# Experts of a mixture in pairs of 64-row half tiles on the two column halves of TensorE

## The diff under test

Each expert now begins on a multiple of 64 rows. 48 half tiles are 24 pairs; the even half tile of a pair is computed with weight columns 0 to 63 of TensorE (output partitions 0 to 63), the odd one with columns 64 to 127. The even half reads its expert's weights from where they are; GpSimd copies those of the odd half to `odd_gu` (three buffers) and `odd_down` (two). The transposes, copies, silu, multiply and transfers stay 128 rows wide, a pair at a time. Buffers of the stage move from `r3` to the free end of `r1`, and the end of the pipeline is rewritten for an even count. Cut to its core:

```diff
-TILES = (TOPK * S - E) // P + E
+ROWS = P // 2
+HALF_TILES = 2 * (((TOPK * S - E) // ROWS + E + 1) // 2)
+TILES = HALF_TILES // 2
...
+        odd_gu = [r3[:, 2048:3072], r3[:, 3072:4096], r1[:, 8192:9216]]
+        odd_down = [r1[:, 9216:9728], r1[:, 9728:10240]]
...
@@ gpsimd, behind the scatter of the rows
+            def odd_expert(j):
+                return pool.value_load(tile_ei[0:1, 2 * j + 1:2 * j + 2], min_val=0, max_val=E - 1)
+
+            def copy_odd_gu(j, e):
+
+                if j == 2:
+                    pool.wait_ge(s_gu, 2 * KC)
+                if j >= 3:
+                    pool.wait_ge(gu_mm, j - 2)
+                nc.gpsimd.tensor_copy(odd_gu[j % 3], wgu_sb[:, bass.ds(e, 1), :].rearrange("p a n -> p (a n)"))\
+                    .then_inc(odd_gu_ready, 1)
+
+            def copy_odd_down(j, e):
+
+                if j >= 2:
+                    pool.wait_ge(dn_mm, j - 1)
+                nc.gpsimd.tensor_copy(odd_down[j % 2], wd_sb[:, bass.ds(e, 1), :].rearrange("p a n -> p (a n)"))\
+                    .then_inc(odd_down_ready, 1)
+
...
+            pool.wait_ge(rows_out, 16 * TOPK * TT)
+            e = [odd_expert(j) for j in range(3)]
+            for j in range(2):
+                copy_odd_gu(j, e[j])
+
+            pool.wait_ge(s_gu, 2 * KC)
+            for j in range(TILES):
+                copy_odd_down(j, e[0])
+                if j + 2 < TILES:
+                    copy_odd_gu(j + 2, e[2])
+                e = e[1:]
+                if j + 3 < TILES:
+                    e.append(odd_expert(j + 3))
...
@@ vector: experts' first rows, the expert of each half tile
-            link(V.tensor_scalar(cnt_i[:, 0, :], total, float(P - 1), None, ALU.add))
-            link(V.tensor_scalar(cnt_i[:, 1, :], cnt_i[:, 0, :], 7, None, ALU.arith_shift_right))
+            link(V.tensor_scalar(cnt_i[:, 0, :], total, float(ROWS - 1), None, ALU.add))
+            link(V.tensor_scalar(cnt_i[:, 1, :], cnt_i[:, 0, :], 6, None, ALU.arith_shift_right))
...
@@ tensor
             def expert_of(j):
-                return pe.value_load(tile_ei[0:1, bass.ds(j, 1)], min_val=0, max_val=E - 1)
+
+                return pe.value_load(tile_ei[0:1, 2 * j:2 * j + 1], min_val=0, max_val=E - 1)
 
             def gate_up(j, b, e, first=False):
                 pe.wait_ge(xT_ready, j + 1)
                 if not first:
                     pe.wait_ge(act_ready, j - 1)
-                w = wgu_sb[:, bass.ds(e, 1), :].rearrange("p a n -> p (a n)")
+                w = (wgu_sb[:, bass.ds(e, 1), :].rearrange("p a n -> p (a n)"), odd_gu[j % 3])
+                pe.wait_ge(odd_gu_ready, j + 1)
                 for k in range(KC):
-                    last = mm(ps[:, 2 + b, 0:2 * I], xT[:, b, k * P:(k + 1) * P],
-                              w[:, k * 2 * I:(k + 1) * 2 * I], k, KC)
+                    for side in range(2):
+                        a = side * ROWS
+                        last = mm(ps[a:a + ROWS, 2 + b, 0:2 * I], xT[:, b, k * P + a:k * P + a + ROWS],
+                                  w[side][:, k * 2 * I:(k + 1) * 2 * I], k, KC)
                 last.then_inc(gu_mm, 1)
...
-                T.matmul(ps[:, 6 + b, :], actT[:, b, :], wd_sb[:, bass.ds(e, 1), :].rearrange("p a n -> p (a n)"),
-                         start=True, stop=True).then_inc(dn_mm, 1)
+                w = (wd_sb[:, bass.ds(e, 1), :].rearrange("p a n -> p (a n)"), odd_down[j % 2])
+                pe.wait_ge(odd_down_ready, j + 1)
+                for side in range(2):
+                    a = side * ROWS
+                    last = T.matmul(ps[a:a + ROWS, 6 + b, :], actT[:, b, a:a + ROWS], w[side],
+                                    start=True, stop=True)
+                last.then_inc(dn_mm, 1)
```

More of the change, by code:

```diff
@@ L46 @@
 LATE = E - TT * D // (KC * 2 * I)
-SHARED_BANKS = (4, 5, 3, 1, 2, 0, 7, 6)
+SHARED_BANKS = (4, 5, 2, 0, 3, 1, 6, 7)
 POOL_TILES = 4
@@ L133, in build @@
         xT = r3[:, 1024:2048].rearrange("p (b n) -> p b n", b=2)
[L134 to L137, removed]
+        odd_gu = [r3[:, 2048:3072], r3[:, 3072:4096], r1[:, 8192:9216]]
+        odd_down = [r1[:, 9216:9728], r1[:, 9728:10240]]
+        sg = r1[:, 10240:10496].rearrange("p (b n) -> p b n", b=2)
+        act_sb = r1[:, 10496:10752].rearrange("p (b n) -> p b n", b=2)
+        actT = r1[:, 10752:11008].rearrange("p (b n) -> p b n", b=2)
+        y_sb = r1[:, 11008:12032].rearrange("p (b n) -> p b n", b=2)
         y_in = wgu_flat[:, 0:TT * TOPK * D].rearrange("p (b k n) -> p b k n", b=TT, k=TOPK)
@@ L152, in build @@
         mxh = sb("mxh", [P, 2, HALF_UNITS])
-        rt = sb("rt", [P, 448])
+        rt = sb("rt", [P, 416 + HALF_TILES])
         mxc = rt[:, 0:16]
@@ L172, in build @@
         cnt = sb("cnt", [P, 4, E])
-        tile_no = rt[0:1, 416:416 + TILES]
+        tile_no = rt[0:1, 416:416 + HALF_TILES]
         tile_cmp = tmp[0:1, 2, 0:TILES * E].rearrange("p (j e) -> p j e", e=E)
-        tile_e = mxh[0:1, :, 0:TILES]
-        tile_ei = sb("tile_ei", [1, TILES], i32)
+        tile_e = mxh[0:1].rearrange("p a n -> p (a n)")[:, 0:HALF_TILES]
+        tile_ei = sb("tile_ei", [1, HALF_TILES], i32)
         ps = ctx.enter_context(nc.psum_tensor("ps", [P, 8, HALF], f32))
@@ L222, in build @@
         dn_mm, y_ready = sem("dn_mm"), sem("y_ready")
+        odd_gu_ready, odd_down_ready = sem("odd_gu_ready"), sem("odd_down_ready")
         y_out = [sem("y_out0"), sem("y_out1")]
@@ L383, in _ @@
             load_rows(1, 1)
-            with sp.Fori(0, (TILES - 3) // 2) as i:
+            with sp.Fori(0, (TILES - 2) // 2) as i:
                 for b in range(2):
@@ L388, in _ @@
                     load_rows(i * 2 + b + 2, b)
-            j = TILES - 3
-            sp.wait_ge(x_tr, j + 1)
-            load_rows(j + 2, 0)
             for t in range(TT):
@@ L415, in _ @@
                            allow_small_or_imprecise_dtypes=True).then_inc(consts, 1)
-            nc.gpsimd.iota(tile_no, pattern=[[1, TILES]], base=0, channel_multiplier=0,
+            nc.gpsimd.iota(tile_no, pattern=[[1, HALF_TILES]], base=0, channel_multiplier=0,
                            allow_small_or_imprecise_dtypes=True).then_inc(consts, 1)
@@ L519, in zero_rows @@
                     .then_inc(zero_out, 16)
-            per = TILES // (KC - 1)
+            per = TILES // KC
             def group(g, par, first=False, last=False, loads=True):
@@ L582, in _ @@
                         in_=h2[:, t, :], in_offset=None).then_inc(rows_out, 16)
-            pool.wait_ge(y_out[0], 16 * ((TILES + 1) // 2))
+            def odd_expert(j):
[12 more added lines that the diff above has]
+                    .then_inc(odd_down_ready, 1)
+            pool.wait_ge(tile_ready, 1)
+            pool.wait_ge(wgu_in, 16 * (NKV + 2))
+            pool.wait_ge(wd_in, 16)
+            pool.wait_ge(rows_out, 16 * TOPK * TT)
[10 more added lines that the diff above has]
+                    e.append(odd_expert(j + 3))
+            pool.wait_ge(y_out[0], 16 * (TILES // 2))
             pool.wait_ge(y_out[1], 16 * (TILES // 2))
@@ L785, in _ @@
             copy_y(1, 1, first=True)
-            with act.Fori(0, (TILES - 3) // 2) as i:
+            with act.Fori(0, (TILES - 4) // 2) as i:
                 for b in range(2):
@@ L791, in _ @@
                     copy_y(j, b)
-            j = TILES - 1
-            copy_act(j, 0)
-            copy_y(j, 0)
+            copy_act(TILES - 2, 0)
+            silu(TILES - 1, 1)
+            copy_y(TILES - 2, 0)
+            copy_act(TILES - 1, 1)
+            copy_y(TILES - 1, 1)
             for t in range(TT):
@@ L1127, in _ @@
             link(V.tensor_tensor(cnt[:, 2, :], cnt[:, 1, :], cnt[:, 0, :], ALU.subtract))
-            link(V.tensor_scalar(cnt[:, 2, :], cnt[:, 2, :], float(P), None, ALU.mult))
+            link(V.tensor_scalar(cnt[:, 2, :], cnt[:, 2, :], float(ROWS), None, ALU.mult))
             link(V.tensor_tensor(lg, ps[:, 2, 0:TT * E].rearrange("p (t e) -> p t e", e=E),
@@ L1135, in _ @@
             V.tensor_copy(pos[:], pos_f[:]).then_inc(pos_ready, 1)
[L1137 to L1142, removed]
+            for a in range(0, HALF_TILES, TILES):
+                link(V.tensor_tensor(tile_cmp, tile_no[:, a:a + TILES].unsqueeze(2).to_broadcast([1, TILES, E]),
+                                     cnt[0:1, 1, :].unsqueeze(1).to_broadcast([1, TILES, E]),
+                                     ALU.is_ge))
+                link(V.tensor_reduce(tile_e[:, a:a + TILES], tile_cmp, AX, ALU.add))
+            link(V.tensor_scalar(tile_no, tile_e, float(E - 1), None, ALU.min))
+            V.tensor_copy(tile_ei[:], tile_no).then_inc(tile_ready, 1)
             for n in range(1, 2 * KC - 1):
@@ L1173, in _ @@
             multiply(1, 1, first=True)
-            with dve.Fori(0, (TILES - 3) // 2) as i:
+            with dve.Fori(0, (TILES - 4) // 2) as i:
                 for b in range(2):
@@ L1178, in _ @@
                     multiply(j, b)
-            multiply(TILES - 1, 0)
```

(18 more changed lines are left out.)

## The computation

```python
x = x + ga * attention(layernorm(x) * (1 + ca) + sa)
x2 = layernorm(x) * (1 + cb) + sb                       # 1024 x 512
gu_s = x2 @ shared_w_gate_up.T                          # 1024 x 1024
g_s, u_s = jnp.split(gu_s, 2, axis=-1)
shared_out = silu(g_s) * u_s @ shared_w_down.T
probs = softmax(x2 @ gate_w.T)                          # 16 experts
topk_vals, topk_idx = jax.lax.top_k(probs, 2)
topk_vals = topk_vals / sum(topk_vals)
combine = sum(one_hot(topk_idx, 16) * topk_vals[..., None], axis=1)
gu = einsum('th,eih->eti', x2, w_gate_up)               # 2 x 128 a expert
g, u = jnp.split(gu, 2, axis=-1)
out_e = einsum('eti,ehi->eth', silu(g) * u, w_down)
out = x + gb * (einsum('eth,te->th', out_e, combine) + shared_out)
```

## Baseline

| | before |
|---|---|
| median of 3 runs | 744.98 us (741.23 to 746.98) |
| profiled execution, its own time | 745.29 us |
| its span | 743.6 us |
| TensorE products, busy | 672.9 us (90%) |
| TensorE weight loads, busy | 311.9 us (42%) |
| VectorE, busy | 469.3 us (63%) |
| ScalarE, busy | 390.4 us (52%) |
| GpSimd, busy | 183.5 us (25%) |
| share of the chain that ended last: PE, DVE, DMA | 62%, 14%, 10% |

### Its profile

One profiled execution on the slowest core, in us unless ns is written; L12 is line 12 of the kernel. 1 busy time (PEld: TensorE's weight loads), 2 busy tenths in 40 slices (PEclk: granted clock), 3 DMA queues, 4 the chain that ended last, 5 costly groups with the idle time before them and its releaser, 6 DMA issues.

```text
span 743.6 us, 10730 instructions
## 1 busy us (share of the span) xinstructions
PE 672.9 (90%) x3189; PEld 311.9 (42%) x3189; DVE 469.3 (63%) x1012; ACT 390.4 (52%) x527; POOL 183.5 (25%) x245
## 2 busy tenths in 40 slices
PE   3998988999999999999996899995999999999991
PEld 2443443333333333333332332332664467767540
DVE  6664897888878888888883683079242245545253
ACT  2751115888888888888885588603410023333220
POOL 2023444132132422222241011045107000000073
PEclk9999897999999999999998799997779999999996
DMA  8676125316142450413358100151205235555273
GB/s 325 288 195 148 47 71 190 124 40 223 50 79 80 101 197 18 107 45 82 80 150 238 35 24 30 38 233 57 113 1 195 87 99 149 163 170 148 94 223 115
DMA packets 44865, 90.23 MB, mean 121 GB/s; under 512 B 16864, under 2 KB 17504, under 8 KB 43168
## 3 DMA queue, kind: packets, MB, share of 16 engines
q1 hardware_dynamic: 22144, 43.36, 18.2%
q0 software_dynamic: 18224, 38.31, 18.1%
q10 hardware_dynamic: 4464, 8.13, 3.1%
HBM read 56.86 MB, written 32.64 MB: 120 GB/s over the span
## 4 chain that ended last, share of the span: by engine, by line
PE 62%; DVE 14%; DMA 10%; issue 6%; POOL 3%; ACT 2%; SPq 1%; POOLq 0%; DVEq 0%; ACTq 0%
PE ps L1212 24%; PE ps L1341 13%; PE ps L1374 13%; DVE mxh L956 7%; PE ps L1360 5%; PE ps L1535 4%; DMA o_d<-r 2%; DMA rt<-o_d 2%; DMA sgu_sb<-in_wqkv 2%; POOL wgu_sb L590 2%; PE ps L1509 2%; DMA k_ring<-k_parts_d 1%; DVE r L952 1%; PE ps L1529 1%; DMA r<-inv_d 1%
## 5 line engine op out<-in xcount | busy, mean ns | idle before, releaser
L704 ACT ACTIVATE rx<-ps 128x1024 f32<-128x1024 f32 x256 | 256.4, 1030 | 71.5 <-PE ps L1360 71.4
L956 DVE TENSOR_REDUCE mxh<-ps 128x1 f32<-128x512 f32 x372 | 239.1, 682 | 32.0 <-PE ps L1341 31.8
L1341 PE MATMUL ps<-k_ring,q_ring 48*128 48x512 f32 x512 | 179.6, 487 | 22.2 <-DVE mxh L956 8.9
L1341 PEld LDWEIGHTS ps<-k_ring,q_ring 48*128 48x128 f32 x512 | 75.9, 190 | 174.3 <-DVE mxh L956 130.0
L1374 PE MATMUL ps<-rx,r 128*32 128x512 f32 x1024 | 140.7, 622 | 0.7 <-ACT rx L704 0.6
L1360 PE MATMUL ps<-q_ring,k_ring 50*128 50x512 f32 x512 | 99.2, 435 | 3.0 <-issue 1.6
L1212 PE MATMUL ps<-r,sgu_sb 128*128 128x512 f32 x208 | 96.5, 624 | 2.0 <-ACT r L737 2.0
L952 DVE CUSTOM_DVE_ANT_0 r<-ps,r 128x512 f32<-128x512 f32 x70 | 48.4, 691 | 44.9 <-PE ps L1341 44.9
L442 POOL DMA_DIRECT2D q_ring<-rt x32 | 18.6, 586 | 193.9 <-DVE rt L992 193.9
L1360 PEld LDWEIGHTS ps<-q_ring,k_ring 50*128 50x128 f32 x512 | 50.9, 192 | 35.4 <-ACT rx L704 29.8
L1212 PEld LDWEIGHTS ps<-r,sgu_sb 128*128 128x128 f32 x208 | 41.1, 201 | 52.7 <-issue 50.3
(11 more groups left out here) (186 smaller groups left out, 571.0 us busy)
## 6 DMA issues: line engine op xcount, KB each, us to landing
r<-rows_d SPq DMA_DIRECT2D x31, 256.0 KB, 3.3
moe_d<-r ACTq DMA_DIRECT2D x31, 256.0 KB, 3.4
rows_d<-c_bc POOLq DMA_DIRECT2D x3, 2560.0 KB, 12.9
wgu_sb<-in_wmod SPq DMA_DIRECT2D x1, 4096.0 KB, 25.9
q_parts_d<-wgu_sb SPq DMA_DIRECT2D x16, 256.0 KB, 3.3
q_ring<-q_parts_d POOLq DMA_DIRECT2D x32, 128.0 KB, 3.7
o_d<-r SPq DMA_DIRECT2D x16, 256.0 KB, 2.4
r<-in_wd SPq DMA_DIRECT2D x1, 4096.0 KB, 12.8
```

Of the source, the lines that this page charges most:

```text
L704: nc.scalar.activation(probs[:, (2 * s + i) % 4, :], ps[:, 2 * i:2 * i + 2, :].rearrange("p b n -> p (b n)"), ACT.Exp, scale=DH ** -0.5).t ...
L956: V.reduce_max(mxh[:, half, slot:slot + 1], bank, AX).then_inc(max_read, 1)
L1341: T.matmul(bank, q_ring[r, par, half, h, t * P:(t + 1) * P], k_ring[r, par, keys:keys + HALF], start=True, stop=True).then_inc(max_slot, 1)
```

## Forecast, written ahead of the run

TensorE was taken to bound the tile stage: 31 tiles of 3.29 us (102.0 us) become 24 pairs of 3.78 us (90.7 us), 11.3 us less, so 745 - 11.3 = 733.7 us; predicted 734 us, range 721 to 750.

## On the chip

The kernel now needs 2.7% less time.

The kernel takes 725.12 us (median of 4 runs, 724.66 to 727.58) against 744.75 us before (4 runs, 741.23 to 746.98). The ratio is 0.973, 95% interval 0.9689 to 0.9772: faster by 19.6 us. The profiled execution took 727.58 us and spans 725.9 us.

A forecast was written before the change was run, and what follows sets the result against it.

The forecast's parts named there:

- What bounds the stage: Tile stage: TensorE alone bounds it, busy 40.00 of 40 us; VectorE, ScalarE and GpSimd have slack (20.39, 13.83, 0.00 us busy).
- The two halves run at once: Gate and up and down products: both 64-column halves overlap, as attention's quarters do, so a pair costs about a tile, 3.29 us.
- the term that was too large: Split products: 0.13 us per load with its product adds 0.39 us to gate and up; down given 0.10 us; pair 3.78 us.
- GpSimd's copies: Odd half's weights: 1536 elements copied a pair in 1.4 to 2.4 us, inside a pair; first copies under the last shared product.
- The tail: Behind the last tile: it only moves forward; no change of its length was priced.
- The strongest way to the other side: Tile stage: halves run one after the other, 5.88 us a pair, kernel 784 us; slower by over 1% given 0.20.

## Review

### Why the prediction was right, and one term too large

**The main cause.** The kernel is faster because 24 steps of the tile stage replace 31, and a step with two column halves (24 pairs of 64-row half tiles) costs almost what a step with one product (31 tiles of 128 rows) did: 3.43 us against 3.29 us. A step holds a gate and up product, a down product and five transposes. The stage fell from 114.6 to 93.6 us in the profiled executions, and the medians by 19.6 us. With 24 steps and one product of 128 columns the stage was 90.4 us (24.2 us less than before); putting the halves back, without the copies, made it 93.6 us (3.2 us more); adding GpSimd's copies left it at 93.6 us. These three parts are the whole of the stage's 21.0 us. Of the 24.2 us, seven steps of 3.28 us are 23.0; the other 1.2 us belong to the end of the pipeline, which was rewritten for an even count: TensorE waited there for 0.24 and 0.52 us in the kernel before and does not after.

**What bounds the stage.** The prediction said TensorE alone, with room on the other engines. That held: in 40 us of the stage TensorE was busy 40.00 us after, too.

**The two halves run at once.** The prediction took this from attention, where products on four column quarters overlap. That held: the halves start 0.01 us apart. It was not free of conditions, and the prediction named none. With the loop turned, so that all the even half's products stand ahead of the odd half's, a pair took 4.35 us and the stage 115.3 us, no better than before the change. The kernel's order, side by side within each chunk, is part of the gain. The Trainium skill, in "TensorE: Matmul & The Clock Gate", Part 3, The mechanism, says that products start and end strictly in program order, only weight loads being pulled ahead. Here the measurement decides otherwise: with the loop turned the odd half's first product started with the even half's fifth of eight, and with blocks of two chunks the two halves' first products started at 642.66 and 642.67 us, three waiting ones being passed.

**What a split product costs: the term that was too large.** The prediction put 0.13 us on each load with its product, so 0.39 us more for gate and up and 0.10 us more for down, 0.49 us a pair. Measured: 0.15 us and nothing, and four quarters in place of two halves, which double the number of loads and products once more, took the same 93.5 us of stage. The 0.34 us too much are 24 x 0.34 = 8.2 us, most of the 9.7 us by which the stage fell more than forecast (21.0 against 11.3 us); most of the rest is the rewritten end of the pipeline. The forecast gain also lies 8.3 us from the measured 19.6 us of the whole kernel, but that this one term seems to fill that distance is luck: the tail's growth, which the prediction did not foresee, hides what the end of the pipeline gave. The mistake was in the reading: attention's eight quarter products "take 1.06 us" from the first start to the last end, and that was set against 2 x 0.43 us from the chain. (Against 0.86 us this is 23% more, not the 24% that the prediction gives.) A product's recorded 617 ns (the median, not the mean) is longer than the 0.43 us after which the next can follow; part of the excess at the end of a group overlaps with what comes next. The kernel before showed the same in its own tile stage, where one gate and up group is 1.89 us from first start to last end and 1.73 us in the chain. Attention's own timeline shows where the rest is. The second four of the eight start 0.46 us after the first four, so at most 0.03 us was lost to issue and loads there. The next product starts 1.00 us after the group's first: it is of 128 columns, and it starts about 0.52 us behind the start of the last quarter product in place of 0.43 us. That is the same 0.52 us as behind the half products of down, and it is paid once a group, not once a load.

```profile
302.16 0.64 PE L1374 MATMUL ps<-rx,r 128*32 128x512 f32 x4
...
302.62 0.61 PE L1374 MATMUL ps<-rx,r 128*32 128x512 f32 x4
303.16 0.50 PE L1341 MATMUL ps<-k_ring,q_ring 48*128 48x512 f32 x2
```

**Where the 0.15 us come from.** Not from the copies or the wait for them (the stage is the same without them), not from the number of loads. With down alone in halves, gate and up fell back to 1.73 us and down rose from 0.86 to 1.01 us. It is the passage from 128 columns to column tiles, once a step, where the weight loads no longer run ahead of the products. The Trainium skill says in "TensorEngine Tiling (Array Packing)", Key Properties, that changing the tiling mode drains the engine; the traces agree, at 0.15 us here. The passage back is hidden rather than free. With down alone in halves the next product of 128 columns started 0.52 us after the start of down's last one, 0.09 us more than that product takes, though VectorE's result had been ready for 0.22 us. In the kernel before, TensorE waited at this place for VectorE in any case (the same two starts lie 0.50 us apart or more, but for one pair with 0.43 us), so the transpose's part of the chain grew only from 0.24 to 0.26 us.

**GpSimd's copies.** Forecast 1.4 to 2.4 us a pair and hidden; measured 1.66 us and hidden, but for the start: the second pair's copy did not fit under the last shared product, and TensorE waited 0.59 us there against 0.48 us without the copies. Outside the stage they are not free either: the last transfer of results took 2.42 us with the copies and 2.05 us without. The kernel's medians, 725.12 us with and 722.63 us without, leave room for such a cost.

**The tail.** The prediction let it only move forward. It grew by 1.5 us in the profiled executions (41.0 to 42.5 us). With the copies (three kernels) it was 42.1 to 42.6 us, without them (four kernels) 41.4 to 42.0 us. The chain puts the 1.5 us in three places: 0.4 us in the last transfer of results (2.04, then 2.42 us), which all kernels with copies have and none without; 0.5 us in front of the first gather (0.26, then 0.81 us), which all kernels of 24 steps have; and 0.6 us in the last gather (4.65, then 5.22 us), which took from 4.37 to 5.22 us without a pattern. Why the first two grew is not shown.

**The strongest way to the other side** was that the halves run one after the other, 5.88 us a pair. It did not come about: even with the loop turned a pair took 4.35 us.

### What to carry to other kernels

When work comes in pieces that fill only part of TensorE's output columns, two column halves with different weights can do two pieces in almost the time of one (3.43 us against 3.29 us here), if the instruction stream alternates between the halves: alternating chunk by chunk took 3.43 us a step, blocks of four product instructions 3.48 us, blocks of eight 4.35 us. When you price a group of products from a profile, take the distance from one group's start to the next one's, or the chain, and never first start to last end: part of the difference overlaps with what follows, and the rest here was paid once for the change of column width, not for each product. Copies that an idle engine makes for the other half cost the stage nothing while they fit: here 1.66 us inside a step of 3.43 us.

### What the runs showed of the hardware that was not expected

- A product started ahead of up to three waiting product instructions of the other column half, and of no more in any pair of the kernel with the loop turned: twice in a pair the first product of one half started with the fifth of eight of the other. Whether the limit counts instructions or whole fp32 products (two instructions each) is not shown.
- 32 loads and 32 products of 32 columns took 1.86 us where 16 and 16 of 64 columns took 1.88 us and 8 and 8 of 128 columns 1.73 us.
- Going over from 128 columns to column tiles costs 0.15 us a time, and it is the same for 32 and 64 columns (steps of 3.43 us with both). Going back shows as 0.52 us between starts where 0.43 us would do, with 32 columns in attention as with 64 in down.
- The part of the kernel before the tile stage took between 583.3 and 593.6 us in the profiled executions, in no order that goes with the kernels' differences. It goes in part with the granted clock up to 583 us, which was 0.95 in the two that started the stage first (583.3 and 585.4 us) and 0.93 in the last (593.6 us); what sets that clock apart between executions stays open. The spread is half the size of the effect under study; the length of the changed stage alone gave verdicts that the total times (716.78 to 726.57 us for one kernel) could not.
